# Attention and routed feed-forward block: GpSimd's last normalisation ahead of its addition, masks summed as one operand, router steps inside attention, second dispatch in one run

**Trace summary.** The page is one execution under the profiler, slowest core; times in us unless marked ns, Lnnn a source line. Parts: engine busy times, 40 slices in busy tenths (PEclk is TensorE's granted clock), DMA queues, the critical chain, the costliest instruction groups (busy, mean ns, idle before and its releaser), DMA issues.

```text
span 152.9 us, 4062 instructions
## 1 busy us (share of the span) xinstructions
PE 141.0 (92%) x1208; PEld 134.0 (88%) x1208; DVE 101.7 (66%) x313; ACT 77.3 (51%) x209; POOL 86.2 (56%) x106
## 2 busy tenths in 40 slices
PE   5998978889999999987988989999999999999991
PEld 5997857779998999986887889999999999999991
DVE  0529789969999996888686877347454364485441
ACT  3178483787464594940255223453675644634131
POOL 3542934395845787211785077777777777776000
PEclk9999999999999999999999999999999999999998
DMA  4999996140000002127967518987779776811343
GB/s 132 333 325 290 271 151 97 31 134 8 0 0 6 2 0 95 47 69 201 291 201 234 182 34 202 336 265 221 209 151 365 256 265 194 273 57 56 101 190 137
DMA packets 20013, 24.50 MB, mean 160 GB/s; under 512 B 3085, under 2 KB 11625, under 8 KB 19993
## 3 DMA queue, kind: packets, MB, share of 16 engines
q1 hardware_dynamic: 17952, 20.57, 47.3%
q0 software_dynamic: 1440, 2.82, 5.9%
q10 hardware_dynamic: 601, 0.87, 1.6%
HBM read 19.91 MB, written 4.33 MB: 159 GB/s over the span
## 4 chain that ended last, share of the span: by engine, by line
PE 76%; DVE 12%; ACT 5%; issue 2%; DMA 2%; DVEq 1%
PE psum L1407 23%; PE psum L1420 13%; PE psum L1469 9%; PE psum L1451 6%; PE psum L1176 3%; PE psum L1178 3%; PE psum L1177 3%; PE psum L1434 2%; DMA ctx_sb<-in_ctx_dram 2%; PE psum L1193 2%; ACT g_room L655 2%; PE psum L1210 1%; PE psum L1246 1%; DVE perm L935 1%; PE psum L1392 1%
## 5 line engine op out<-in xcount | busy, mean ns | idle before, releaser
L1407 PE MATMUL psum<-probT,w 128*128 128x128 f32 x368 | 45.2, 276 | 0.3 <-ACT probT L741 0.3
L1407 PEld LDWEIGHTS psum<-probT,w 128*128 128x128 f32 x368 | 43.0, 192 | 0.5 <-ACT probT L741 0.5
L752 ACT ACTIVATE prob<-psum,bias_col 128x128 f32<-128x128 f32 x92 | 26.3, 368 | 33.4 <-PE psum L1407 32.3
L1110 DVE SCALAR_TENSOR_TENSOR probT<-psum,bias_col,prob 128x128 f32<-128x128 f32 x92 | 26.1, 345 | 23.2 <-ACT prob L752 22.8
L585 POOL DMA_INDIRECT g_room<-xf_scratch,idx x22 | 22.1, 1003 | 17.6 <-DVE idx L1040 5.9
L1420 PE MATMUL psum<-w,probT 128*128 x184 | 24.6, 277 | 1.6 <-DVE probT L1110 1.6
L547 POOL TENSOR_TENSOR prob<-prob,rowsum 128x1232 f32<-128x1232 f32 x8 | 18.0, 2250 | 11.7 <-DVE rowsum L848 11.7
L1420 PEld LDWEIGHTS psum<-w,probT 128*128 128x128 f32 x184 | 22.4, 191 | 2.0 <-issue 2.0
L594 POOL DMA_INDIRECT y_scratch<-xnT,out_row x16 | 16.3, 1018 | 5.5 <-issue 4.0
L1469 PE MATMUL psum<-vo,probT 128*128 128x128 f32 (+1 forms) x160 | 19.3, 276 | 0.0
L1469 PEld LDWEIGHTS psum<-vo,probT 128*128 128x128 f32 (+1 forms) x160 | 18.5, 192 | 0.0
(11 more groups left out here) (181 smaller groups left out, 202.3 us busy)
## 6 DMA issues: line engine op xcount, KB each, us to landing
w<-in_L_ffn_W_dram SPq DMA_DIRECT2D x54, 256.0 KB, 5.4
early<-in_L_xattn_W_kv_dram SPq DMA_DIRECT2D x2, 512.0 KB, 5.9
y_scratch<-zero_rows SPq DMA_DIRECT2D x2, 512.0 KB, 8.7
x_sb<-in_x_dram SPq DMA_DIRECT2D x2, 256.0 KB, 4.8
early<-in_L_xattn_W_q_dram SPq DMA_DIRECT2D x1, 512.0 KB, 5.9
early<-in_L_xattn_W_out_dram SPq DMA_DIRECT2D x1, 512.0 KB, 8.3
early<-in_L_ffn_b_dram SPq DMA_DIRECT2D x1, 512.0 KB, 3.8
xf_scratch<-xf SPq DMA_DIRECT2D x2, 256.0 KB, 2.2
```

What stands on the lines that cost most here:

```text
L752: act.activation(silu[:, j % 2, c, :], psum[:, 2 * (j % 2), c * P:(c + 1) * P], ACT.Silu, bias=bias_col[:, 0, bass.ds(expert, 1), c]).then ...
L1110: dve.scalar_tensor_tensor(out=hT[:, j % 2, c, :], in0=psum[:, 2 * (j % 2) + 1, c * P:(c + 1) * P], scalar=bias_col[:, 1, bass.ds(expert[j ...
L1407: ins = pe.matmul(psum[:, 2 * (j % 2) + a, c * P:(c + 1) * P], w13[:, j % WR, a, c * P:(c + 1) * P], xt[:, j % XR, :], start=True, stop=True)
```

**Timings so far.**

| what | value |
|---|---|
| median of 3 runs | 154.48 us (154.41 to 155.7) |
| the profiled execution's own time | 154.62 us |
| span of the profiled execution | 152.9 us |
| granted TensorE clock | 0.997 of full speed |
| PE busy | 141.0 us (92%), 1,208 instructions |
| PEld busy | 134.0 us (88%) |
| DVE busy | 101.7 us (66%) |
| ACT busy | 77.3 us (51%) |
| POOL busy | 86.2 us (56%) |
| chain that ended last, by engine | PE 76%, DVE 12%, ACT 5%, issue 2%, DMA 2% |

**Computes.**

```python
x = x + xattn(layernorm(x), ctx, W_q, W_kv, W_out, gamma, beta)   # softmax over 77 rows, 16 heads
h = layernorm(x)
probs = softmax(h @ Wg + bg)                     # 8 experts
top_v, top_i = top_k(probs, 2)
top_v = top_v / (sum(top_v) + 1e-6)
combine = sum over k of top_v[k] * one_hot(top_i[k], 8)
for e in range(8):
    a = silu(h @ W1[e] + b1[e]) * (h @ W3[e] + b3[e])     # 128 -> 512
    out += combine[..., e] * (a @ W2[e] + b2[e])          # 512 -> 128
return x + out
```

**Modification.** On GpSimd the last attention tile is normalised before the addition for tile 4, which came first; the additions for tiles 6 and 7 move there from VectorE, behind copies out of PSUM by ScalarE; and the expert numbers of the second dispatch (`other_experts`) are worked out there and no longer on VectorE, with `last_powers` after the gathers. On TensorE and ScalarE the router's steps stand inside attention's: `logits(0)` in the middle of `attend` of tile 4, `count_ranks(0)` after one group of transposes of tile 6. `sel` is a sum over the pair's axis of one operand where it was the addition of two. On VectorE the second dispatch (`other_bases` to `one_hots(2)`) is one run ahead of `gated(1)`, the expert numbers are read into registers at other places, and the first one-hot matrix stands ahead of `idx`. At the end x2 of the second half is no longer multiplied by the identity on TensorE but added on VectorE. Declarations of the three new semaphores and most unchanged lines are left out.

```diff
         out_row = sb("out_row", [P, NT], U32)
-        ended = sb("ended", [1, NT - FULL, E])
+        ended = sb("ended", [1, E, NT - FULL])
         end_e = sb("end_e", [1, E])
...
             for t in range(T):
-                if t >= LAG_T:
+                if LAG_T <= t < T - 1:
                     add_x(t - LAG_T)
...
                               allow_small_or_imprecise_dtypes=True).then_inc(iota_n_ok, 1)
+            add_x(T - 1 - LAG_T)
             for n in range(TWICE + 1, TWICE + G - 1):
...
+            def add_last(t):
+
+                pool.wait_ge(y_copied, t - FIRST + 1)
+                pool.wait_ge(x2_ok, t)
+                pool.tensor_tensor(x2[:, t, :], x_sb[:, t, :], y_out[:, t, :], ALU.add).then_inc(x2_ok, 1)
+
+            def other_experts():
+
+                pool.wait_ge(base_ok, 1)
+                pool.tensor_tensor(end_e[:, :], base[0:1, :], padded[0:1, :], ALU.add).then_inc(eid_p, 1)
+                pool.wait_ge(eid_p, 1)
+                pool.tensor_tensor(end_e[:, :], end_e[:, :], taken_e[0:1, :], ALU.add).then_inc(eid_p, 1)
+                pool.wait_ge(eid_p, 2)
+                pool.tensor_tensor(ended[:, :, :], iota_j[0:1, FULL:NT].rearrange("p (o j) -> p o j", o=1).broadcast_to([1, E, NT - FULL]),
+                                   end_e[:, :].rearrange("p (e o) -> p e o", o=1).broadcast_to([1, E, NT - FULL]),
+                                   ALU.subtract).then_inc(eid_p, 1)
+                pool.wait_ge(eid_p, 3)
+                pool.tensor_scalar(ended[:, :, :], ended[:, :, :], 0.0, None, ALU.is_ge).then_inc(eid_p, 1)
+                pool.wait_ge(eid_p, 4)
+                for k in range(3):
+                    some = E >> (k + 1)
+                    pool.tensor_tensor(ended[:, 0:some, :], ended[:, 0:some, :], ended[:, some:2 * some, :], ALU.add).then_inc(eid_p, 1)
+                    pool.wait_ge(eid_p, 5 + k)
+                pool.tensor_scalar(eid[:, FULL:NT], ended[:, 0, :], float(E - 1), None, ALU.min).then_inc(eid_ok, 1)
+
             shift_logits(range(0, FIRST), G - 1, shift_ok)
+            for t in groups[2]:
+                add_last(t)
...
                 if j == FULL:
-                    last_powers()
+                    other_experts()
                 gather(j)
+            last_powers()
...
-            def empty_pT(t):
+            def empty_pT(t, ahead_of=None, first=None):
                 for i, g in enumerate(pt_groups):
+                    if i == ahead_of:
+                        first()
                     act.wait_ge(st_mm, slot[("pT", t, i)] + 1)
...
             exps(TB + LAG_T)
+            empty_x2T(0)
             empty_pT(TB + 1)
-            empty_x2T(0)
             empty_y(TB)
             normed(0)
-            empty_pT(TB + 2)
-            empty_x2T(1)
+            empty_pT(TB + 2, 1, lambda: empty_x2T(1))
             empty_pT(TB + 3)
...
             act.preload_act_table(ACT.Silu)
+            for t in groups[2]:
+                act.wait_ge(*((y_own, t - T + 4) if t in Y_OWN else (st_mm, slot[("y", t)] + 1)))
+                act.activation(y_out[:, t, :], y_bank(t), ACT.Copy).then_inc(y_copied, 1)
...
                 act.activation(y_back[:, 0, t, :], y_back[:, 0, t, :], ACT.Copy, scale=gate_w[:, 0, t:t + 1]).then_inc(first_w, 1)
-            act.wait_ge(own_mm, 2)
-            act.activation(xn[:, TB:T, :], OWN_AT[1].rearrange("p (t d) -> p t d", d=P), ACT.Copy).then_inc(o_ok_2, 1)
             act.wait_ge(o_ok_2, 1)
...
                                        ALU.is_equal))
-                dve.tensor_tensor(sel[:, g.start:g.stop, :], mask[:, g.start:g.stop, 0, :], mask[:, g.start:g.stop, 1, :],
-                                  ALU.add).then_inc(sel_ok, 1)
+                with nc.allow_low_precision(reason="flags are zero or one"):
+                    dve.tensor_reduce(sel[:, g.start:g.stop, :], mask[:, g.start:g.stop, :, :].rearrange("p t k e -> p t e k"),
+                                      AX.X, ALU.add).then_inc(sel_ok, 1)
...
                 link(dve.tensor_tensor(low_pad[:, :, 0:E], lower[:, :, :], over_pairs(padded[:, :], E), ALU.mult))
-                link(dve.tensor_reduce(base[:, :], low_pad[:, :, :], AX.X, ALU.add))
+                dve.tensor_reduce(base[:, :], low_pad[:, :, :], AX.X, ALU.add).then_inc(base_ok, 1)
+                dve.wait_ge(base_ok, 1)
...
                                   ALU.mult).then_inc(hit_ok, 1)
-
-            def other_experts():
-
-                link(dve.tensor_tensor(end_e[:, :], base[0:1, :], padded[0:1, :], ALU.add))
-                link(dve.tensor_tensor(end_e[:, :], end_e[:, :], taken_e[0:1, :], ALU.add))
-                link(dve.tensor_tensor(ended[:, :, :], iota_j[0:1, FULL:NT].rearrange("p (j o) -> p j o", o=1).broadcast_to([1, NT - FULL, E]),
-                                       end_e[:, :].rearrange("p (o e) -> p o e", o=1).broadcast_to([1, NT - FULL, E]), ALU.is_ge))
-                link(dve.tensor_reduce(eid_f[:, FULL:NT], ended[:, :, :], AX.X, ALU.add))
-                dve.tensor_scalar(eid[:, FULL:NT], eid_f[:, FULL:NT], float(E - 1), None, ALU.min).then_inc(eid_ok, 1)
...
             first_tiles()
+            first_one_hots()
+            load_expert(0)
             dve.wait_ge(idx_1_mm, 1)
             dve.tensor_scalar(idx[:, 0:FULL], FIRST_AT, row_base[:, 0:1], None, ALU.add).then_inc(idx_1_ok, 1)
-            first_one_hots()
-            add_direct(6)
-            add_direct(7)
+            late_stats(6)
+            late_stats(7)
             taken_blocks()
-            load_expert(0)
             shifts(2)
...
             gated(0)
-            other_bases()
-            other_experts()
             load_expert(1)
             load_expert(2)
+            other_bases()
             ranks(2)
             blocks_of(2)
+            other_tiles()
+            one_hots(2)
+            gated(1)
             dve.wait_ge(ld["bias"], 16)
             bias_down(0)
-            gated(1)
-            other_tiles()
-            one_hots(2)
             other_rows()
             gated(2)
+            load_expert(3)
+            load_expert(4)
             bias_down(1)
...
             dve.tensor_tensor(xn[:, 0:TB, :], xn[:, 0:TB, :], y_back[:, 1, 0:TB, :], ALU.add).then_inc(o_ok, 1)
+            dve.wait_ge(own_mm, 2)
+            dve.tensor_tensor(xn[:, TB:T, :], x2[:, TB:T, :], OWN_AT[1].rearrange("p (t d) -> p t d", d=P), ALU.add).then_inc(o_ok_2, 1)
...
                 for t in range(T):
-                    ins = pe.matmul(own_at(t), back_to[:, n, t * P:(t + 1) * P], y_sb[:, j % YR, :], start=(n == 0 and t == 0),
+                    ins = pe.matmul(own_at(t), back_to[:, n, t * P:(t + 1) * P], y_sb[:, j % YR, :], start=(n == 0 and t % TB == 0),
                                     stop=(n == DIRECT - 1 and t == TB - 1), skip_group_check=True)
...
             tokens_x2T(0)
-            attend(TB, open_y(TB), range(CH))
+            bank = open_y(TB)
+            attend(TB, bank, range(CH // 2))
             logits(0)
+            attend(TB, bank, range(CH // 2, CH))
             attend(TB + 1, open_y(TB + 1), range(CH))
-            for i in range(len(pt_groups)):
-                prob_T(TB + 2, i)
+            prob_T(TB + 2, 0)
             count_ranks(0)
             tokens_x2T(1)
-            for i in range(len(pt_groups) - 1):
+            for i in range(1, len(pt_groups)):
+                prob_T(TB + 2, i)
+            logits(1)
+            for i in range(len(pt_groups)):
                 prob_T(TB + 3, i)
-            logits(1)
-            prob_T(TB + 3, len(pt_groups) - 1)
             bank = open_y(TB + 2)
...
             expert_xT(1)
-            count_ranks(2)
-            up(1)
+            up(1, lambda: count_ranks(2))
             load_expert(2)
...
             expert_xT(4)
+            slot_rows(T * K, tile_hit, OTHER_AT, hit_ok, idx_mm)
             down(1)
...
             load_expert(4)
-            slot_rows(T * K, tile_hit, OTHER_AT, hit_ok, idx_mm)
             down(2)
...
             pe.wait_ge(xt_ok, NT)
-            for t in range(TB, T):
-                pe.matmul(own_at(t), ident[:, :], x2[:, t, :], start=(t == TB), stop=False, skip_group_check=True)
             for n in range(DIRECT):
```

More of the change, by code:

```diff
@@ L256, in build @@
         perm_ok = sem("perm_ok")
+        y_copied = sem("y_copied")
+        base_ok = sem("base_ok")
+        eid_p = sem("eid_p")
         hit_ok = sem("hit_ok")
```

**Forecast.** The prediction took TensorE to bound the kernel from 89.6 us on, so gains could come only from the router stretch and the tail: 154.5 - 1.3 - 0.8 = 152.4 us, range 151.5 to 153.9.

**After the run.** Change in run time: -0.5%.

The changed kernel took 154.22 us (median of 18 runs, 153.3 to 155.23) beside 154.78 us for the kernel before (18 runs, 154.41 to 155.9). The ratio is 0.995, 95% interval 0.993 to 0.9969: 0.56 us faster by the medians and 0.8 by the ratio, where 2.1 were forecast.

The account below looks back on a forecast made before the run.

Parts of the forecast that it names:

- router stretch: Ahead of the expert loop, where VectorE's serial chain makes TensorE wait: 1.3 us less up to `down(2)`, with the later `down(1)`.
- `down(1)`, which was expected 0.3 us later: In the router stretch: `other_tiles` and `one_hots(2)`, about 2.7 us, stand ahead of `gated(1)`; start near 84.4 against 84.10.
- The third group's flags: On VectorE, `load_expert(0)` leaves the place ahead of `shifts(2)`, with 0.95 us idle; flags about 0.9 us earlier.
- nothing in the change shortens that loop: Expert loop: PE busy the whole 52 us, so time can come only from the router stretch and the tail.
- a way to slower: GpSimd: `other_experts` ending near 86, not 83.3, delays tile 5's weights and the loop: 155.8 us; slower given 0.08.
- The tail's 0.8 us: Kernel's end: identity matmuls go, 0.9 us their own; 0.60 us ACT copy becomes VectorE addition of about 0.7; net about 0.8.
- 0.3 us at the second count: Router: moving the GpSimd normalisation and `logits(0)` gives only some 0.3 us, because TensorE is full there.

**Why the prediction was right on the router stretch and wrong on the sum.**

(Where times of two traces are compared here, each has the start of its own router means on TensorE taken off, 52.00 us before and 53.20 after.)

The main cause of the measured outcome: the change makes TensorE earlier at the end of the expert loop (by 1.97 us in its trace, by 1.49 and 2.30 in two more traces with the same order there), and most of this is lost because the same change puts `last_powers`, 3.3 us of GpSimd with a 2.95 us power, into GpSimd's row of gathers and scatters, which has no slack. Before, it ran in idle time ahead of the second dispatch's first gather. The changed kernel is 0.5% faster (ratio 0.993 to 0.9969). With the power replaced by a 0.22 us addition, and nothing else different, it is 1.64% faster than the kernel before (0.9789 to 0.9884), 152.15 us: the power alone costs 1.1%, about 1.8 us. In the kernel before, putting `last_powers` behind the fifth to seventh gather alone costs 1.44% (1.0091 to 1.0196), 156.9 us.

- That the second dispatch in one run on VectorE and `other_experts` on GpSimd relieve the router stretch was right in mechanism and too small in size: 1.3 us were forecast at `down(2)`, 1.97 measured (88.45 before, 87.68 after). `down(1)`, which was expected 0.3 us later, starts 0.5 earlier (84.10 before, 84.80 after). The third group's flags came 1.56 us earlier and not 0.9 (77.94 before, 77.58 after): besides the register load that left their chain, `up(0)`, behind whose first half their logits stand, starts 1.15 us earlier (74.69 before, 74.74 after), since the first one-hot matrix, now built ahead of `idx`, starts 1.05 us earlier (71.55 before, 71.70 after).
- The step that failed was the first: "nothing in the change shortens that loop", from which it followed that a gain ahead of the loop reaches the end whole, and in which the move of `last_powers` into the loop was put at nothing. It took TensorE's 52.00 busy us of 52.00 as proof that TensorE alone bounds the loop. GpSimd's 39.47 us looked like 76%. But 40 DMAs with 0.30 us between them make 51.5 us: two engines bound the loop, and what GpSimd had to spare ahead of the last scatter was 0.88 us of idle time less the usual 0.30, so 0.58. The last scatter ends 0.55 us earlier in the changed kernel (141.54 before, 142.19 after), and no more could come through it, since the row's first scatters and gathers begin where they began (eighth gather at 91.95 before, 93.13 after): the 3.28 us by which the fifth gather came earlier are the 3.3 of `last_powers`.
- GpSimd's row was considered as a way to slower, but only by late expert numbers and late weights: 155.8 us if `other_experts` ended near 86 us. It ended at 83.91 (30.7 behind the router means, which is 82.7 on the clock of the kernel before), and no trace shows TensorE waiting for weights.
- The elementwise work itself took longer on GpSimd: five operations from 79.90 to 81.09 on VectorE before, eight from 80.58 to 83.91 on GpSimd after, 1.19 us against 3.33; of these the first three, of the same sizes in both, took 0.15, 0.15 and 0.29 us on VectorE and 0.19, 0.19 and 0.42 on GpSimd. The Trainium skill, in "GPSIMD Engine Reference", section "4.1 Engine selection", advises VectorE for elementwise work and calls GpSimd about half as fast at it with two inputs. The trace agrees in direction, with factors of 1.27 to 1.45 at these small sizes. No engine is seen waiting for these eight: GpSimd idled 2.14 us behind them.
- The tail's 0.8 us did not come. The new tail alone, on the kernel before, measured 0.9995 (0.9971 to 1.002), where 0.8 us would be 0.995; the old tail put back into the changed kernel measured 0.9938 (0.9913 to 0.9963) against 0.995. The forecast subtracted TensorE's 0.9 us as if TensorE stood alone at the end. The landing of `y_back` stood close behind it: 3.4 us after the read was issued the first part is used (142.93 to 146.35), and with the new tail on the kernel before, VectorE waited 0.61 us for the second part. Behind it come VectorE's multiply, its addition and, in the new tail, the second addition of 0.68 us. With the old tail in the changed kernel the copy on ScalarE runs beside VectorE's addition instead (149.22 and 148.96).
- Added up in the forecast's own terms: the router stretch gave about 2 us instead of 1.3, the tail 0 instead of 0.8, and the power, which had no term, took 1.8. Without the power the kernel is 2.5 us faster, near the 2.1 of the forecast; that nearness is luck, since one term was too small and the other too large.
- Moving GpSimd's normalisation ahead of its addition and the router steps inside attention was expected to give 0.3 us at the second count (the router's, of tiles 4 and 5). The first tile-hit matrix starts 0.39 us earlier (70.56 before, 71.37 after). No run had this part alone, so its share of the end stays argued.
- What stays open: with `last_powers` ahead of the fifth gather the kernel measured 0.9868 (0.9827 to 0.9909), 1.3 us better than the change by the ratios, while its one trace, of its slowest execution, shows only 0.40 us, which is less than two traces of the same code can differ by. In that trace TensorE waits 0.7 us for the fifth gather and its last pair of `down` starts 1.1 us later than in the changed kernel. The interval is 1.3 us wide, so how much that place is worth is not settled, only that it is better than inside the row.

**What to carry to other kernels.**

Count an engine that issues DMAs by its busy time plus the gap ahead of each of its instructions, not by the share of busy time; here a row at 77% was full. When a serial stretch is shortened, look which other engine's row is nearly as long as the one that seems to bound it, and put nothing into that row that had stood in idle time. Work taken out of a tail is worth only the distance to the next thing that the tail waits for, here a read of rows that a scatter has just written.

**What the runs showed of the hardware.**

A power of 128x16 elements took 2.95 us on GpSimd, an addition of the same size, operands and place 0.22 us: a factor of 13.

An indirect DMA of one block (128 rows of 512 bytes) occupied GpSimd in the expert loop for 0.94 to 1.05 us as a rule, up to 1.41, and 0.30 us stood ahead of the next, whether gather or scatter. The last scatter of the changed kernel took 2.25 us from its issue to the release of the read behind it, and a gather of gates in the same chain 2.79. The Trainium skill gives a fixed cost of about 2.0 us for such a DMA in "DMA: Bandwidth & Descriptors", section "Anatomy of one DMA — SWDGE (gpsimd) path", most of it waiting for the write's receipt. The 2.25 us agree with it, the 2.79 lie above; no run here shows how the time divides.

The head of the kernel varied by 1.4 us between the profiled executions with the same work there (the router means start at 51.81 to 53.20 us). The sixteen transposes at 4 us whose result nobody reads spanned 2.31 us in the profiled execution before and 3.62 in the one after, at a granted clock that reads 1.00 in the window from 4 to 8 us of both. Over all eight executions the late heads are those with the long spans: 2.31 and 2.41 us where the means start at 52.00 and 51.81, 2.87 to 3.18 where they start at 52.19 to 52.74, 3.62 and 3.62 where they start at 53.11 and 53.20. What makes the difference was not tried.
